# Two chained attention layers: low halves ahead of x1, slots 1 to 3 reordered, k and q written by part, last output by column halves

## The edit

- In slots 3 to 14 VectorE makes the fourth low half of the probabilities ahead of the two x1 saves. TensorE runs four, no longer five, steps of the output sum ahead of the next batch's pgv 0.
- In slots 0 and 1 the high half of ctx two batches ahead is cast by ScalarE, no longer by VectorE, and VectorE saves x1 ahead of pgv 1.
- The drains of pgv 2 and 3 of batch 2 move from slot 2 to the end of slot 1; theta of slot 2 gets a `pv_ps` bank; the scores of batch 0 move ahead of wy; x's high and low half for slot 3 are made earlier in slot 2.
- In slot 3 mt and pgv 0 of the next batch move ahead.
- k and q are written to DRAM in four transfers by part, no longer by quarter of the positions.
- At the end the first two normalisations move ahead of the last low half, and the second half of the last output is computed, added and stored in two column halves.

```diff
--- before.py
+++ after.py
@@ -101,7 +101,7 @@
             return [dict(pgv0=ring_ps[0], pgv1=ring_ps[1], pgv2=s_ps[2], pgv3=s_ps[3], theta=pv_ps[0], mt=pv_ps[1],
                          t1=pv_ps[1], wy0=s_ps[2], wy1=s_ps[3], kq=pv_ps[0]),
                     dict(pgv1=ring_ps[1], theta=pv_ps[1]),
-                    dict(pgv1=pv_ps[0], pgv3=pv_ps[1], wy0=pv_ps[0], wy1=pv_ps[1])][n]
+                    dict(pgv1=pv_ps[0], pgv3=pv_ps[1], theta=pv_ps[0], wy0=pv_ps[1], wy1=pv_ps[0])][n]
 
         def bank(batch, item):
             usual = ring_ps[0 if item in BANKS[0] else 1]
@@ -212,6 +212,8 @@
         inv_written = [sem(f"inv_written{p}") for p in range(2)]
         inv_spread = [sem(f"inv_spread{p}") for p in range(2)]
 
+        last_stored = sem("last_stored")
+
         bn_steps, std_ready = sem("bn_steps"), sem("std_ready")
         ww_scale_done = sem("ww_scale_done")
         ww_scaled_done, ww_ready, ww_saved = sem("ww_scaled_done"), sem("ww_ready"), sem("ww_saved")
@@ -277,12 +279,13 @@
                 p = a.of2()
                 sp.wait_ge(kl_saved, count(a, 1, 1))
                 sp.wait_ge(ql_saved, count(a, 1, 1))
-                for r in range(REP):
-                    sp.dma_start(kq_dram[p][:, :, r, :], kq_parts[p][r * D:(r + 1) * D].bitcast(F32)).then_inc(kq_written[p], 16)
+                for t in range(4):
+                    sp.dma_start(kq_dram[p][:, t].rearrange("d r n -> r d n"),
+                                 kq_parts[p][:, t].bitcast(F32)).then_inc(kq_written[p], 16)
 
             def stack_kq(a):
                 p = a.of2()
-                sp.wait_ge(kq_written[p], a.uses2() * (16 * REP))
+                sp.wait_ge(kq_written[p], a.uses2() * (16 * 4))
                 for group, pair in enumerate((slice(KH, QH + 1), slice(KL, QH + 1, 2), slice(KH, QL + 1, 2))):
                     sp.dma_start(kq_st[p][group * D:(group + 1) * D].bitcast(F32),
                                  kq_dram[p][:, pair].rearrange("d t r n -> d t (r n)")).then_inc(kq_stacked[p], 16)
@@ -356,13 +359,15 @@
             def end():
                 for c in range(CK):
                     store(Batch(0, LAST - 1), c)
-                for c in range(CK):
-                    sp.wait_ge(last_out_saved, c + 1)
-                    sp.dma_start(out_rows[LAST, c], out_sb[LAST % 2][:, c, :]).then_inc(out_free[LAST % 2], 16)
+                parts = ((0, slice(0, N)), (1, slice(0, N // 2)), (1, slice(N // 2, N)))
+                for n, (c, cols) in enumerate(parts):
+                    sp.wait_ge(last_out_saved, n + 1)
+                    sp.dma_start(out_rows[LAST, c][:, cols], out_sb[LAST % 2][:, c, cols]).then_inc(last_stored, 16)
 
             run_slots(sp, slot, end)
-            for p in range(2):
-                sp.wait_ge(out_free[p], 16 * CK * (B // 2 + 1))
+            sp.wait_ge(out_free[0], 16 * CK * (B // 2 + 1))
+            sp.wait_ge(out_free[1], 16 * CK * (B // 2))
+            sp.wait_ge(last_stored, 16 * 3)
 
 
         @block.gpsimd
@@ -398,9 +403,11 @@
             split_low(Batch(0, 1))
 
             def slot(s):
+                if is_static(s, 2):
+                    split_x(s.plus(1))
                 if at_least(s, 2):
                     add_out(s.plus(-2), 0)
-                if at_most(s, B - 2):
+                if at_most(s, B - 2) and not is_static(s, 2):
                     split_x(s.plus(1))
                 if at_least(s, 2):
                     add_out(s.plus(-2), 1)
@@ -512,6 +519,7 @@
                     nc.scalar.activation(exp_warm[:], bn[:, 1, :], ACT.Exp)
                     save_theta_high(s)
                     save_mt(s)
+                    split_high(s.plus(2))
                     save_v_high(s.plus(1), 0)
                     save_t1_high(s)
                     save_v_high(s.plus(1), 1)
@@ -529,11 +538,11 @@
                     exponential(b, 1)
                     save_k_high(s)
                     save_q_high(s)
+                    save_v_high(s.plus(1), 2)
                     exponential(b, 2)
+                    save_v_high(s.plus(1), 3)
                     exponential(b, 3)
                 elif is_static(s, 2):
-                    save_v_high(s, 2)
-                    save_v_high(s, 3)
                     save_theta_high(s)
                     save_mt(s)
                     save_v_high(s.plus(1), 0)
@@ -556,6 +565,7 @@
                     save_v_high(s, 3)
                     if is_static(s, 3):
                         save_theta_high(s)
+                        save_mt(s)
                         transposed_exponential(c, 0)
                         save_pt_high(c, 0)
                         transposed_exponential(c, 1)
@@ -565,7 +575,10 @@
                         transposed_exponential(c, 1)
                         save_theta_high(s)
                     save_pt_high(c, 1)
-                    save_mt(s)
+                    if is_static(s, 3):
+                        save_v_high(s.plus(1), 0)
+                    else:
+                        save_mt(s)
                     transposed_exponential(c, 2)
                     if is_static(s, LAST):
                         save_pt_high(c, 2)
@@ -574,7 +587,8 @@
                         save_pt_high(c, 3)
                     else:
                         save_pt_high(c, 2)
-                        save_v_high(s.plus(1), 0)
+                        if not is_static(s, 3):
+                            save_v_high(s.plus(1), 0)
                         save_t1_high(s)
                         transposed_exponential(c, 3)
                         save_pt_high(c, 3)
@@ -748,12 +762,14 @@
                     dve.wait_ge(inv_spread[b.of2()], b.uses2() * 16)
                 nc.vector.tensor_tensor(scaled[:, c, :], pv_ps[c][:], inv_all[b.of2()][:], ALU.mult).then_inc(scaled_done, 1)
 
-            def save_last_out(c):
+            def save_last_out(c, cols):
                 b = Batch(0, LAST)
-                dve.wait_ge(pv_ready, LAST * CK + c + 1)
+                dve.wait_ge(pv_ready, LAST * CK + c + 1 + (cols.start > 0))
                 if c == 0:
                     dve.wait_ge(out_free[b.of2()], b.uses2() * (16 * CK))
-                nc.vector.tensor_tensor(out_sb[b.of2()][:, c, :], pv_ps[c][:], x1[b.of4()][:, c, :],
+
+                src = s_ps[2][:, 0:N // 2] if cols.start > 0 else pv_ps[c][:, cols]
+                nc.vector.tensor_tensor(out_sb[b.of2()][:, c, cols], src, x1[b.of4()][:, c, cols],
                                         ALU.add).then_inc(last_out_saved, 1)
 
             def save_pt_low(b, i):
@@ -780,10 +796,9 @@
                     split_x_high(s.plus(1))
                     save_pgv(s.plus(1), 0)
                     save_t1_low(s)
-                    split_high(s.plus(2))
-                    save_pgv(s.plus(1), 1)
                     for h in range(CK):
                         save_x1(s, h)
+                    save_pgv(s.plus(1), 1)
                     save_k_low(s)
                     save_q_low(s)
                 elif is_static(s, 1):
@@ -793,18 +808,18 @@
                     split_x_high(s.plus(1))
                     save_pgv(s.plus(1), 0)
                     save_t1_low(s)
-                    split_high(s.plus(2))
-                    save_pgv(s.plus(1), 1)
                     for h in range(CK):
                         save_x1(s, h)
+                    save_pgv(s.plus(1), 1)
                     row_max(b, range(NT))
                     save_k_low(s)
                     save_q_low(s)
+                    save_pgv(s.plus(1), 2)
+                    save_pgv(s.plus(1), 3)
                     row_inverse(b)
                 elif is_static(s, 2):
-                    save_pgv(s, 2)
-                    save_pgv(s, 3)
                     save_theta_low(s)
+                    split_x_high(s.plus(1))
                     save_pgv(s.plus(1), 0)
                     save_t1_low(s)
                     for h in range(CK):
@@ -818,7 +833,6 @@
                     row_max(b, range(1, NT))
                     save_k_low(s)
                     save_q_low(s)
-                    split_x_high(s.plus(1))
                     scale_out(c, 0)
                     row_inverse(b)
                     scale_out(c, 1)
@@ -829,6 +843,7 @@
                     if is_static(s, 3):
                         save_theta_low(s)
                         save_pt_low(c, 0)
+                        save_pgv(s.plus(1), 0)
                     else:
                         save_pt_low(c, 0)
                         save_theta_low(s)
@@ -845,11 +860,12 @@
                         scale_out(c, 0)
                     else:
                         save_pt_low(c, 2)
-                        save_pgv(s.plus(1), 0)
+                        if not is_static(s, 3):
+                            save_pgv(s.plus(1), 0)
                         save_t1_low(s)
+                        save_pt_low(c, 3)
                         for h in range(CK):
```

(48 more changed lines are left out.)

## The program it belongs to

```python
def _L0_xattn_ref(x, x_2, ...):                                 # x_2 = ctx
    g_x = _conv1x1(g_w, g_b, x_2).transpose(0, 2, 1)
    theta_x = _conv1x1(theta_w, theta_b, x).transpose(0, 2, 1)
    phi_x = _conv1x1(phi_w, phi_b, x_2)
    W = jnp.einsum('bnc,bcm->bnm', theta_x, phi_x) / phi_x.shape[-1]
    y = jnp.einsum('bnm,bmc->bnc', W, g_x).transpose(0, 2, 1)
    wy = _conv1x1(w_w, w_b, y)
    inv_std = jax.lax.rsqrt(bn_var + EPS)
    wy = bn_gamma[None, :, None] * (wy - bn_mean[None, :, None]) * inv_std[None, :, None] + bn_beta[None, :, None]
    return wy + x

def _L1_xattn_ref(x1, x2, Wq, bq, Wk, bk, Wv, bv):              # x1 = result of L0, x2 = ctx
    q = jnp.einsum('bcn,dc->bnd', x1, Wq) + bq
    k = jnp.einsum('bcn,dc->bdn', x2, Wk) + bk[:, None]
    v = jnp.einsum('bcn,dc->bdn', x2, Wv) + bv[:, None]
    attn = jax.nn.softmax(jnp.einsum('bnd,bdm->bnm', q, k), axis=2)
    attn_out = jnp.einsum('bcm,bnm->bcn', v, attn)
    return attn_out + x1
```

## The kernel as it stood

| | before |
|---|---|
| time, median of 3 | 324.46 us |
| profiled execution, its own time | 324.54 us |
| its span | 322.7 us |
| PE busy | 310.4 us (96%) |
| DVE busy | 238.4 us (74%) |
| ACT busy | 170.0 us (53%) |
| POOL busy | 124.2 us (38%) |
| DMA | 41.00 MB, mean 127 GB/s |
| chain that ended last | PE 85%, DVE 7%, ACT 3%, issue 2%, DMA 2% |
| granted TensorE clock | 1.00 in every stretch |
| start to start of back-to-back 512-column matmuls of the output sum | 0.23 us |

### Its profile

The page is one execution under the profiler, slowest core; times in us unless marked ns, Lnnn a source line. Parts: engine busy times, 40 slices in busy tenths (PEclk is TensorE's granted clock), DMA queues, the critical chain, the costliest instruction groups (busy, mean ns, idle before and its releaser), DMA issues.

```text
span 322.7 us, 5402 instructions
## 1 busy us (share of the span) xinstructions
PE 310.4 (96%) x1823; PEld 240.1 (74%) x1823; DVE 238.4 (74%) x453; ACT 170.0 (53%) x403; POOL 124.2 (38%) x70
## 2 busy tenths in 40 slices
PE   7989789899999999999999999999999999999995
PEld 3768668677778788787878778787777878787674
DVE  6576848568787777878777787878778787857782
ACT  4723439265755545575554557555455745546650
POOL 2652200805427090542709063270906327060320
PEclk9999999999999999999999999999999999999999
DMA  7603244363625525344453634455253625138023
GB/s 275 246 26 123 74 101 139 74 173 115 175 87 125 186 72 174 114 121 145 134 177 74 173 108 119 151 128 182 76 169 119 178 78 143 36 85 179 33 67 130
DMA packets 32880, 41.00 MB, mean 127 GB/s; under 512 B 7406, under 2 KB 15854, under 8 KB 32860
## 3 DMA queue, kind: packets, MB, share of 16 engines
q1 hardware_dynamic: 32716, 40.73, 43.0%
q10 hardware_dynamic: 144, 0.01, 0.0%
HBM read 28.22 MB, written 12.51 MB: 126 GB/s over the span
## 4 chain that ended last, share of the span: by engine, by line
PE 85%; DVE 7%; ACT 3%; issue 2%; DMA 2%; POOL 1%; SPq 0%; DVEq 0%; POOLq 0%
PE ring_ps L917 36%; PE pv_ps L1097 27%; PE ring_ps L925 4%; PE s_ps L1049 4%; PE ring_ps L1002 4%; PE s_ps L1038 3%; PE ring_ps L1010 2%; DMA pgv_raw<-w_pgv_dram 2%; PE pv_ps L917 1%; DVE x L738 1%; DVE shift L674 1%; POOL x_l L379 1%; ACT probs L470 1%; PE s_ps L917 1%; PE ring_ps L1081 1%
## 5 line engine op out<-in xcount | busy, mean ns | idle before, releaser
L384 POOL TENSOR_TENSOR out_sb<-scaled,x 128x512 f32<-128x512 f32 x30 | 48.0, 1602 | 173.0 <-DVE scaled L749 173.0
L470 ACT ACTIVATE probs<-s_ps,shift 128x512 f32<-128x512 f32 x60 | 41.1, 689 | 42.6 <-DVE shift L674 42.6
L465 ACT CAST v_h<-ring_ps 128x256 fp32r<-128x256 f32 x60 | 22.4, 373 | 70.1 <-PE ring_ps L917 70.1
L761 DVE TENSOR_TENSOR pt_l<-pt,pt_h 128x512 fp32r<-128x512 f32 x56 | 46.6, 833 | 13.2 <-ACT pt_h L484 13.2
L1097 PE MATMUL pv_ps<-pt_l,v_h 128*128 128x512 f32 x128 | 54.7, 427 | 0.6
L1097 PE MATMUL pv_ps<-pt_h,v_h 128*128 128x512 f32 x128 | 53.5, 418 | 0.5 <-ACT pt_h L488 0.3
L1097 PE MATMUL pv_ps<-pt_h,v_l 128*128 128x512 f32 x128 | 50.6, 396 | 0.0
L697 DVE TENSOR_TENSOR phig<-ring_ps,pack_a 128x256 f32<-128x256 f32 x60 | 25.3, 422 | 25.1 <-ACT v_h L465 23.8
L379 POOL TENSOR_TENSOR x_l<-x_sb,x_h 128x1024 fp32r<-128x1024 f32 x16 | 38.9, 2432 | 12.1 <-DVE x_h L615 9.4
L917 PE MATMUL ring_ps<-pgv_wh,ctx_h 128*128 128x512 f32 x120 | 38.2, 399 | 1.4 <-DVE theta_l L726 0.8
L674 DVE TENSOR_REDUCE shift<-s_ps 128x1 fp32r<-128x512 f32 x60 | 37.3, 680 | 1.3 <-PE s_ps L1038 1.3
(11 more groups left out here) (156 smaller groups left out, 493.9 us busy)
## 6 DMA issues: line engine op xcount, KB each, us to landing
ctx_sb<-ctx_dram SPq DMA_DIRECT2D x16, 512.0 KB, 5.2
x_sb<-x_dram SPq DMA_DIRECT2D x16, 512.0 KB, 3.4
out_dram<-out_sb SPq DMA_DIRECT2D x32, 256.0 KB, 2.1
kq_st<-kq_dram SPq DMA_DIRECT2D x45, 128.0 KB, 2.9
kq_dram<-kq_parts SPq DMA_DIRECT2D x60, 64.0 KB, 2.1
inv_all<-inv_dram SPq DMA_DIRECT2D x15, 256.0 KB, 4.2
pgv_raw<-w_pgv_dram SPq DMA_DIRECT2D x1, 512.0 KB, 4.9
klast_all<-klast_dram SPq DMA_DIRECT2D x4, 128.0 KB, 3.9
```

What stands on the lines that cost most here:

```text
L384: nc.gpsimd.tensor_tensor(out_sb[b.of2()][:, c, :], scaled[:, c, :], x1[b.of4()][:, c, :], ALU.add).then_inc(out_saved, 1)
L470: nc.scalar.activation(probs[:, j, :], s_ps[j][:], ACT.Exp, bias=shift[:, j:j + 1].bitcast(F32), accum_out=rowsum[:, j:j + 1]).then_inc(ex ...
L761: nc.vector.tensor_tensor(pt_l[:, i, :], pt[:, i, :], pt_h[:, i, :].bitcast(F32), ALU.subtract).then_inc(ptl_saved, 1)
```

## On the chip

Change in run time: -3.0%.

The kernel after takes 314.95 us (median of 5, 314.37 to 315.79) against 324.46 us before: 9.5 us less, a ratio of 0.9701 with a 95% interval of 0.9677 to 0.9725. Its profiled execution, the fastest of the five, took 314.37 us, with a span of 312.2 us.

What follows compares the result with a forecast made beforehand. The prediction took the kernel to be bound by time TensorE loses between matmuls: 324.5 - 4.0 (slots 1 to 3) - 3.5 (slots 3 to 14) - 0.5 (the end) = 316.5 us, range 314.0 to 320.5.

Steps and rivals of the forecast that it cites:

- Slots 0 to 3: Slots 1 to 3, 20 to 80 us: reordered work fills TensorE's 5.5 us of idle time; 4.0 us counted as saved.
- The two stalls of every slot: Slots 3 to 14: TensorE's losses of 0.19 us (fourth low half) and 0.15 us (first wy) go; 3.5 of 4.1 us counted.
- The fear that ScalarE would deliver too late: Slots 3 to 14: ScalarE may not deliver the fourth high half early enough, so 3.5 of 4.1 us is counted.
- The end: Last probabilities' 0.57 us wait and last add shorten, weight loads of 12 matmuls double; together 0.5 us saved.
- The other side: x1 delays k and q, slot loss 0.34 becomes 0.7 us, ScalarE eats early gain: about 325.5 us; slower 0.03.

## Review

### Why the prediction was right, and which of its terms were off

The change made the kernel 9.5 us faster (ratio 0.9701 of 324.46 us); 316.5 us was forecast, 8.0 us less, in a range of 314.0 to 320.5. The reason given was the right one: TensorE bounds the kernel, and the change closes waits and stalls of TensorE. The largest part, 5.2 us, comes from the first slots, where TensorE's idle time up to the fifth slot (slot 4) fell by 4.15 us.

Four parts of the change were put alone on the kernel before: the new order of the first slots took off 5.2 us, the fourth low half ahead of x1 3.3, four instead of five steps of the output sum ahead of pgv 0 (the next batch's first projection) 1.4, and the new end 1.3. That is 11.2 us, and the whole change without its new writes of k and q took off 11.1 us (ratio 0.9658). The parts add up, so none hides another; this holds to about half a microsecond, since slot 3's share of the two stalls is counted twice in the sum and the medians give 11.7 and 11.2 us in place of 11.2 and 11.1. The writes of k and q by part then gave back about 1.7 us. They had no term in the forecast, the other terms together were too small by some 3 us, and that the total came out near is in part luck.

- **Slots 0 to 3.** Forecast: 4.0 us of the 5.5 us that TensorE stood idle between 20 and 80 us. Alone, the new order of these slots took off 5.2 us (ratio 0.9839). As a count of idle time the forecast was right: up to slot 4's transposed scores TensorE was idle for 7.42 us before and for 3.27 us with the new order, 4.15 us less. What it left out is the time that does not show as idle: TensorE was busy for 1.55 us less with as many matmuls, presumably because fewer of them start late behind a wait. Four waits, 3.5 us together, are gone from the list: for the low half of x, for theta's low half, for x1 and for the high half of t1. Which move closed which was not tested one by one.
- **The two stalls of every slot.** Forecast: 0.19 us at the fourth low half and 0.15 us at the first wy (the product that x1 is made from), in each of 12 slots, 3.5 us after a discount. Measured in the profiles: 4.2 us over 11 slots, 0.38 a slot, and both distances at the normal 0.23 us. The single sizes were wrong in opposite ways. The fourth low half ahead of x1, alone, gave 0.28 us a slot: the matmul behind a stalled one starts 0.34 us after it instead of 0.23, and that 0.11 us goes too. The four steps ahead of pgv 0, alone, gave 0.11 us a slot: here too the next matmul had been late (0.31 us), but pgv 0, now earlier, loses 0.09 us at its own start. The fear that ScalarE would deliver too late did not come true.
- **The end.** Forecast: 0.5 us, since 24 matmuls of 256 columns would pay for double the weight loads. Alone, the end took off 1.3 us (ratio 0.9959). The wait of 0.57 us for the normalisation went as forecast; the 24 matmuls, 0.118 us apart, take 2.83 us where 12 of 512 columns take 2.80, and the end of the span comes 0.55 us sooner behind the start of the last add.
- **The writes of k and q.** They had no term in the forecast at all, and with them the kernel takes about 1.7 us more, of which 0.7 are shown to be theirs: with the whole change and the old writes the kernel takes 313.61 us, with the new writes 315.31 us, the kernel before being at 324.8 us beside both. By part, the transfer that reads k and q back is issued 5.0 us after the first write, by quarter 4.1 us. In slot 1 of the kernel after, the scores that need it wait 0.35 us, and the matmul group behind them starts 0.71 us later than with the old writes (33.95 against 33.24 us). That the writes cause the other 1.0 us is not shown: in the execution that was the median, a wait of 0.70 us in slot 15 goes with it, and that wait comes with the old writes as well (0.61 us in one profile).
- **The other side.** The strongest counter-case was that x1, now behind the low half, would hold up k and q in every slot, and that ScalarE's longer chain would eat the gain of the first slots. Neither came: in slot 4 of the kernel after x1 is done by 86.27 us (both saves start at 84.87 and last 1.40), and TensorE comes to k only at 88.20 us; the first slots gained 5.2 us. The 325.5 us given for this case is not what its terms add up to: 0.36 us more in 12 slots, no gain in the first slots and 0.5 us at the end make 324.5 + 4.3 - 0.5 = 328.3 us.

### What to carry to other kernels

Where one engine never rests, read the distance from one start to the next and not the idle time alone: a repeated distance above the normal one, times the slots, is the gain, and the one behind it belongs to the stall. When a transfer is cut another way, ask how much time its reader leaves it: the scores of slot 1 came 8.4 us after the first write of k and q before the change, and 8.5 us after it in the new order with the old writes, without waiting; with the new writes they had to wait until 9.0 us. Put parts of a change on alone, and the one that costs shows itself.

### What the runs showed of the hardware

A stalled matmul of 512 columns cost more than its wait here: its successor starts 0.34 us behind it instead of 0.23 us (91.27 and 91.61 us in the run with four steps ahead of pgv 0 alone; 91.23 and 91.46 where the stall is gone). Behind the stalled wy of the kernel before it was 0.31 us (88.72 and 89.03).

Weight loads did not slow matmuls of half the width. The timeline of TensorE and that of its weight loads in the kernel after:

```profile
307.47 0.28 PE L1133 MATMUL pv_ps<-pt_l,v_h 128*128 128x256 f32 x1
307.58 0.28 PE L1133 MATMUL pv_ps<-pt_h,v_h 128*128 128x256 f32 x1
```

```profile
307.47 0.19 PEld L1133 LDWEIGHTS pv_ps<-pt_h,v_h 128*128 128x128 f32 x1
307.58 0.19 PEld L1133 LDWEIGHTS pv_ps<-pt_h,v_l 128*128 128x128 f32 x1
```

The record of a load starts with the matmul before the one it serves, and its 0.19 us end after that next matmul has begun, so the records do not tell what a load costs. The starts do: at the full granted clock they are 0.118 us apart with 256 columns and 0.233 us with 512, so hardly anything (2 x 0.118 - 0.233 = 0.003 us) is left that does not go with the columns. The Trainium skill's page "TensorE: Matmul & The Clock Gate", section "Part 3: Packing small matmuls — row/col tiling", says in one line that a weight load overlaps a matmul in flight only where they use different groups of rows, and in another that loads into a background weight buffer are pulled ahead of such matmuls as well. Here all use all 128 rows; the trace disagrees with the first line taken by itself, and decides, and it leaves room for the second, though no row names the buffer.
